# Expert tiles with eight buffers, places worked out in one pass, padding written ahead, loads on two queues

### What is the reference?

```python
t = h.reshape(b * s, d)                                  # 9280 tokens x 128
probs = softmax(t @ gate_W + gate_b)                     # 8 experts
idx, gw = argmax(probs), max(probs)
hid = gelu(einsum('nd,edf->enf', t, W1) + b1[:, None])   # FF = 512
out_all = einsum('enf,efd->end', hid, W2) + b2[:, None]
out = einsum('ne,end->nd', one_hot(idx, 8), out_all) * gw[:, None]
return x_with_attention + out                            # per token
```

### Which lines change?

The number of load buffers becomes eight (`TB`), in rooms that are free by then; the output buffers stay four (`OB`). The start row and expert of all 44 tiles come from one pass of VectorE over 44 x 8 values instead of one pass a tile. The padding is written after the routing of the last chunk but one, as 56 plain transfers of 128 rows from SyncE, seven behind each expert's rows, and the last chunk's scatters wait for them and write over the first of them; the 16 scatters of before are gone, and the regions are larger. The second weights and the second bias are loaded by ScalarE's queue, issued between the GELUs of the tiles.

```diff
+OB = 4
+TILE_WORDS = 1024 + 2 * ROW + D + 4
 MT = 256
 TOKENS = B * N
-REGION = TOKENS + MT
+PADS = (T + MT + 126) // 128
+REGION = TOKENS - T + 128 * PADS
 TILES = (TOKENS + E * (MT - 1)) // MT
-TILES += -TILES % 4
+TB = 8
...
+        trig_all = trig_buf[:, :, :, :, :].rearrange("p s a j k -> p (s a j k)")
+        places = [trig_all[:, TILE_WORDS * b:TILE_WORDS * b + TILE_WORDS] for b in range(5)]
+        places += [trig_w[:, TILE_WORDS * b:TILE_WORDS * b + TILE_WORDS] for b in range(2)]
+        places += [qk_room[:, 0:TILE_WORDS]]
...
-        tail_ids = sb("tail_ids", [128, TB, 2], I32)
+        tail_out = [attn_flat[:, 2048 + MT * b:2048 + MT * b + MT].rearrange("p (a d) -> p a d", a=2) for b in range(OB)]
+        tail_ids = sb("tail_ids", [128, OB, 2], I32)
...
+            sp.wait_ge(padded_at, 1)
+            for e in range(E):
+                start = sp.value_load(pad_start[0:1, e:e + 1], min_val=0, max_val=E * REGION - 128 * PADS)
+                for u in range(PADS):
+                    sp.dma_start(expert_rows[bass.ds(start + 128 * u, 128)], pad_rows[:, :]).then_inc(padded, 16)
...
-                sp.wait_ge(tile_at, k + 1)
-                take_waits(sp, sp_waited)
-                start = sp.value_load(where_i[0:1, b, 0:1], min_val=0, max_val=E * REGION)
-                e = sp.value_load(where_i[0:1, b, 1:2], min_val=0, max_val=E - 1)
+                start = sp.value_load(where_i[0:1, of_tile(k), 0:1].rearrange("p a b -> p (a b)"), min_val=0, max_val=E * REGION)
+                e = sp.value_load(where_i[0:1, of_tile(k), 1:2].rearrange("p a b -> p (a b)"), min_val=0, max_val=E - 1)
                 loaded = tile_loaded[b]
                 sp.dma_start(tail_w[b][:, 0:FF], W1[bass.ds(e, 1)].rearrange("e d f -> d (e f)")).then_inc(loaded, 16)
-                sp.dma_start(tail_w[b][:, FF:].rearrange("p (k d) -> p k d", k=FC),
-                             W2[bass.ds(e, 1)].rearrange("e (k p) d -> p (e k) d", p=128)).then_inc(loaded, 16)
                 sp.dma_start(tail_b1[b], b1_cols[bass.ds(e, 1)].rearrange("e p k -> p (e k)")).then_inc(loaded, 16)
-                sp.dma_start(tail_b2[b], b2[bass.ds(e, 1)].to_broadcast([128, D])).then_inc(loaded, 16)
-                if first:
-                    sp.wait_ge(routed, 80 * CHUNKS + 16 * 2 * E)
+                if first and k == 0:
+                    sp.wait_ge(routed, 80 * CHUNKS)
                 sp.dma_start(tail_rows[b], expert_rows[bass.ds(start, MT)].rearrange("(a p) c -> p a c", a=2)
                              ).then_inc(loaded, 16)
+            sp.wait_ge(tile_at, 2)
+            take_waits(sp, sp_waited)
             for b in range(TB):
                 load_tile(b, b, True)
             with sp.Fori(1, TILES // TB) as i:
                 for b in range(TB):
                     load_tile(TB * i + b, b, False)
-            for b in range(TB):
-                sp.wait_ge(stored[b], 32 * (TILES // TB))
+            for b in range(TILES % TB):
+                load_tile(TILES - TILES % TB + b, b, False)
+            for b in range(OB):
+                sp.wait_ge(stored[b], 32 * (TILES // OB))
...
+                    if isinstance(c, int) and c == CHUNKS - 1:
+                        pool.wait_ge(padded, 16 * E * PADS)
+                        take_waits(pool, pool_waited)
...
-            pool.wait_ge(padded_at, 1)
-            for a in range(2):
-                for e in range(E):
-                    nc.gpsimd.indirect_dma_start(
-                        out=expert_rows, out_offset=bass.IndirectOffsetOnAxis(ap=pad_index[:, a, e:e + 1], axis=0),
-                        in_=pad_rows[:, :], in_offset=None).then_inc(routed, 16)
...
+                    if isinstance(c, int) and c == CHUNKS - 2:
+                        need(dve, r_dve, ROUTE_DVE, "run", c)
+                        v.tensor_copy(pad_start[:, :], run[0:1]).then_inc(padded_at, 1)
...
-            def place_tile(k, b):
-
-                at = 6 + E + PLACE * k
-                dve.wait_ge(place, at)
-                v.tensor_scalar(tile_no[:, :], tile_no[:, :], 1.0, None, ALU.add).then_inc(place, 1)
-                dve.wait_ge(place, at + 1)
-                v.tensor_scalar(past[:, :], cum[:, :], tile_no[:, 0:1], None, ALU.is_le).then_inc(place, 1)
-                dve.wait_ge(place, at + 2)
-                v.tensor_reduce(where[:, 0:1], past[:, :], AX, ALU.add).then_inc(place, 1)
-                v.tensor_tensor(past_cum[:, :], past[:, :], cum[:, :], ALU.mult).then_inc(place, 1)
-                dve.wait_ge(place, at + 4)
-                v.tensor_reduce(where[:, 1:2], past_cum[:, :], AX, ALU.max).then_inc(place, 1)
-                v.tensor_scalar(where[:, 3:4], where[:, 0:1], float(E - 1), None, ALU.min).then_inc(place, 1)
-                dve.wait_ge(place, at + 6)
-                v.tensor_tensor(where[:, 1:2], tile_no[:, :], where[:, 1:2], ALU.subtract).then_inc(place, 1)
-                v.tensor_scalar(where[:, 2:3], where[:, 0:1], float(REGION), None, ALU.mult).then_inc(place, 1)
-                dve.wait_ge(place, at + 8)
-                v.scalar_tensor_tensor(out=where[:, 2:3], in0=where[:, 1:2], scalar=float(MT), in1=where[:, 2:3],
-                                       op0=ALU.mult, op1=ALU.add).then_inc(place, 1)
-                dve.wait_ge(place, at + 9)
-                v.tensor_scalar(where_i[:, b, :], where[:, 2:4], float(E * REGION), None, ALU.min).then_inc(tile_at, 1)
-                v.memset(past_cum[:, 0:1], 0.0).then_inc(place, 1)
+            at = 3 + E
+            cum_of = cum[:, :].unsqueeze(1).to_broadcast([1, TILES, E])
+            dve.wait_ge(place, at)
+            v.tensor_tensor(past[:, :, :], cum_of, tile_no[:, :].unsqueeze(2).to_broadcast([1, TILES, E]),
+                            ALU.is_le).then_inc(place, 1)
+            dve.wait_ge(place, at + 1)
+            v.tensor_reduce(where[:, 0], past[:, :, :], AX, ALU.add).then_inc(place, 1)
+            v.tensor_tensor(past_cum[:, :, :], past[:, :, :], cum_of, ALU.mult).then_inc(place, 1)
+            dve.wait_ge(place, at + 3)
+            v.tensor_reduce(where[:, 1], past_cum[:, :, :], AX, ALU.max).then_inc(place, 1)
+            v.tensor_scalar(where[:, 3], where[:, 0], float(E - 1), None, ALU.min).then_inc(place, 1)
+            v.tensor_scalar(where[:, 2], where[:, 0], float(REGION), None, ALU.mult).then_inc(place, 1)
+            dve.wait_ge(place, at + 6)
+            v.tensor_tensor(where[:, 1], tile_no[:, :], where[:, 1], ALU.subtract).then_inc(place, 1)
+            dve.wait_ge(place, at + 7)
+            v.scalar_tensor_tensor(out=where[:, 2], in0=where[:, 1], scalar=float(MT), in1=where[:, 2],
+                                   op0=ALU.mult, op1=ALU.add).then_inc(place, 1)
+            dve.wait_ge(place, at + 8)
+            v.tensor_scalar(where_i[:, :, 0], where[:, 2], float(E * REGION), None, ALU.min).then_inc(tile_at, 1)
+            v.tensor_copy(where_i[:, :, 1], where[:, 3]).then_inc(tile_at, 1)
...
-                if not isinstance(k, int):
-                    dve.wait_ge(stored[b], 32 // TB * (k - b))
-                v.tensor_copy(tail_ids[:, b], tail_rows[b][:, :, 2 * D + 1]).then_inc(tile_ids, 1)
+                if not isinstance(k, int) or k >= OB:
+                    dve.wait_ge(stored[b % OB], stores_until(k, b))
+                v.tensor_copy(tail_ids[:, b % OB], tail_rows[b][:, :, 2 * D + 1]).then_inc(tile_ids, 1)
...
+            def load_second(k, b, first):
+
+                if not first:
+                    act.wait_ge(tile_done, k - TB + 1)
+                    take_waits(act, act_waited)
+                e = act.value_load(where_i[0:1, of_tile(k), 1:2].rearrange("p a b -> p (a b)"), min_val=0, max_val=E - 1)
+                act.dma_start(tail_w[b][:, FF:].rearrange("p (k d) -> p k d", k=FC),
+                              W2[bass.ds(e, 1)].rearrange("e (k p) d -> p (e k) d", p=128)).then_inc(tile_w2[b], 16)
+                act.dma_start(tail_b2[b], b2[bass.ds(e, 1)].to_broadcast([128, D])).then_inc(tile_w2[b], 16)
+
+            act.wait_ge(tile_at, 2)
+            take_waits(act, act_waited)
+            for b in range(TB):
+                load_second(b, b, True)
             for b in range(TB):
                 gelu(b, b, b < 2)
-            with act.Fori(1, TILES // TB) as i:
+                if b >= 2:
+                    load_second(TB + b - 2, b - 2, False)
+            with act.Fori(1, TILES // TB - 1) as i:
                 for b in range(TB):
                     gelu(TB * i + b, b, False)
+                    load_second(TB * i + TB + b - 2, (b - 2) % TB, False)
+            for k in range(TILES // TB * TB - TB, TILES):
+                gelu(k, k % TB, False)
+                if k + TB - 2 < TILES:
+                    load_second(k + TB - 2, (k - 2) % TB, False)
...
                 pe.wait_ge(tile_gelu, FC * (k + 1))
+                pe.wait_ge(tile_w2[b], loads_of_tile(k, b, 32))
```

(96 more changed lines are left out.)

### What does the profiler show before the change?

How to read it: one execution, slowest core, us unless ns; L and a number is a source line. 1 busy time by engine, 2 the same in 40 slices (tenths; PEclk the granted TensorE clock), 3 DMA queues, 4 the chain that set the end, 5 groups by cost and what they waited for, 6 DMA issues and landing times.

```text
span 3059.2 us, 56400 instructions
## 1 busy us (share of the span) xinstructions
PE 2235.1 (73%) x20869; PEld 1478.9 (48%) x20869; DVE 2028.9 (66%) x4750; ACT 1675.9 (55%) x1520; POOL 573.6 (19%) x499
## 2 busy tenths in 40 slices
PE   3678787877787878777777878787878767454776
PEld 3435454545454535454545444454545344334665
DVE  2487787776858585858585868686777865332443
ACT  0276566665656575656574747565666656111332
POOL 0011030302121111212121212030303020103333
PEclk6687887878888787979787878787878868657998
DMA  7412030303030303030303021111301000005564
GB/s 96 51 16 32 13 43 13 43 13 44 13 44 5 45 8 47 9 48 9 48 9 47 9 36 21 27 30 15 42 13 21 1 9 1 8 4 155 156 167 110
DMA packets 159188, 116.34 MB, mean 38 GB/s; under 512 B 39703, under 2 KB 149207, under 8 KB 158928
## 3 DMA queue, kind: packets, MB, share of 16 engines
q1 hardware_dynamic: 143760, 95.97, 20.1%
q0 software_dynamic: 15104, 16.57, 2.0%
q10 hardware_dynamic: 64, 0.20, 0.0%
HBM read 95.64 MB, written 17.74 MB: 37 GB/s over the span
## 4 chain that ended last, share of the span: by engine, by line
PE 40%; DVE 21%; issue 13%; ACT 11%; POOL 5%; DMA 5%; SPq 4%; DVEq 0%; ACTq 0%; POOLq 0%
PE psum L1346 7%; ACT trig_buf L1102 6%; PE psum L1281 6%; DVE kbuf L763 5%; PE psum L1455 5%; PE psum L1469 4%; DVE m L830 3%; POOL rstd L504 3%; DMA trig_buf<-expert_rows 3%; ACT trig_buf L1169 3%; PE psum L1301 2%; PE psum L1570 2%; DVE kbuf L771 2%; PE psum L1266 2%; DVE bn L691 2%
## 5 line engine op out<-in xcount | busy, mean ns | idle before, releaser
L1102 ACT ACTIVATE trig_buf<-kbuf 128x2320 f32<-128x2320 int16 x512 | 1067.7, 2135 | 140.8 <-PE psum L1346 109.1
L1346 PE MATMUL psum<-trig_buf,trig_w 128*32 128x290 f32 x8192 | 689.0, 464 | 140.3 <-ACT trig_buf L1102 94.0
L763 DVE TENSOR_SCALAR kbuf<-x2T,lut_s,lut_b 128x580 int16<-128x580 f32 x1024 | 553.6, 602 | 51.6 <-issue 44.7
L1346 PEld LDWEIGHTS psum<-trig_buf,trig_w 128*32 128x32 f32 x8192 | 236.1, 119 | 445.7 <-ACT trig_buf L1102 189.8
L773 DVE TENSOR_SCALAR kbuf<-kbuf 128x4640 int16<-128x4640 int16 x256 | 350.7, 1370 | 8.8
L1281 PE MATMUL psum<-patches,patch_w 96*128 96x143 f32 x1024 | 265.0, 426 | 50.5 <-DMA patches<-in_x_dram 39.9
L1281 PEld LDWEIGHTS psum<-patches,patch_w 96*128 96x128 f32 x1024 | 229.9, 264 | 83.8 <-DMA patches<-in_x_dram 45.0
L501 POOL TENSOR_SCALAR ve<-mv 116x5 f32<-116x5 f32 x80 | 29.7, 372 | 1166.6 <-DVE mv L696 1166.6
L1169 ACT ACTIVATE trig_buf<-psum 73x1160 f32<-73x1160 f32 (+1 forms) x128 | 145.1, 1134 | 188.4 <-PE psum L1455 188.2
L830 DVE TENSOR_REDUCE m<-psum 73x8 f32<-73x1160 f32 (+1 forms) x128 | 173.7, 1357 | 93.9 <-PE psum L1437 93.9
L1455 PE MATMUL psum<-qk_room 32*73 32x145 f32 (+1 forms) x2048 | 151.9, 439 | 112.5 <-ACT trig_buf L1169 110.0
(11 more groups left out here) (281 smaller groups left out, 3459.6 us busy)
## 6 DMA issues: line engine op xcount, KB each, us to landing
patches<-in_x_dram SPq DMA_DIRECT2D x192, 143.0 KB, 4.4
patches<-in_x_dram SPq DMA_DIRECT2D x192, 142.3 KB, 6.0
trig_buf<-in_L_ffn_W_dram SPq DMA_DIRECT2D x88, 256.0 KB, 3.3
trig_buf<-expert_rows SPq DMA_DIRECT2D x44, 258.0 KB, 3.8
trig_buf<-in_L_ffn_b_dram SPq DMA_DIRECT2D x44, 64.0 KB, 3.5
out_dram<-attn_room,tail_ids POOLq DMA_INDIRECT x88, 3.9
expert_rows<-rows,row_index POOLq DMA_INDIRECT x80, 4.4
trig_buf<-b_cols SPq DMA_DIRECT2D x44, 2.0 KB, 3.3
```

The source lines that it names most:

```text
L763: i = v.tensor_scalar(kbuf[:, b, 1, j], x2T[:, :], lut_s[:, n:n + 1], lut_b[:, n:n + 1], ALU.mult, ALU.add)
L1102: a.activation(trig_buf[:, g % 2, cs], kbuf[:, g % KB, cs], ACT.Sin, bias=MINUS_PI, scale=FROM_LUT).then_inc(t_act, 1)
L1346: i = mm(acc_ps[32 * j:32 * j + 32, half, 0:HALF], trig_w[:, at:at + 32], trig_buf[:, g % 2, cs, j, HALF * half:HALF * half + HALF], start ...
```

### How fast was the old version?

| what | value |
|---|---|
| median of three runs | 3065.7 us (3063.1 to 3066.38) |
| the profiled execution's own time | 3060.95 us |
| its span | 3059.2 us |
| busy over the span: TensorE, VectorE, ScalarE, GpSimd | 73%, 66%, 55%, 19% |
| from 2620.00 to 2747.00 us: TensorE busy, granted clock, DMA share | 67.76 us, 0.56, 0.02 |
| from 2747.00 to 2780.60 us: the same | 0.00 us, 0.50, 0.34 |
| from 2860.00 to 2940.00 us: the same | 55.39 us, 0.91, 0.58 |
| scatters of routed rows, of outputs: median from issue to landing | 4.4 us, 3.9 us |

### What happened to the run time?

Run time went down by 3.0%.

The changed kernel takes 2974.85 us (median of four runs, 2973.15 to 2978.41) against 3066.04 us (median of four, 3063.1 to 3075.36): 91 us less, ratio 0.9698, 95% interval 0.9672 to 0.9724. The profiled execution took 2978.41 us, the longest of the four, and its span is 2976.7 us. The kernel before was profiled in an execution shorter than its other four (3060.95 us), so the two traces differ by 82.5 us and not by 91.

A forecast was written before the change was run, and what follows sets the result against it. The prediction took padding scatters and then late loads of rows to bound the kernel after the last routing. 19 us from the padding and 58 us from the tiles made 77 us, giving 2989 us, range 2969 to 3010.

The forecast's parts named there:

- Which side: Whole kernel: forecast as faster with chance 0.97, same 0.01, slower 0.02.
- the ring of loads: Tiles after the last routing: the chain is mostly late-issued loads of a tile's rows, 269 us for 44 tiles, 6.1 each.
- The time of the tiles: 44 tiles after the last routing: 211 us instead of 269, a gain of 58 us, at 4.6 us a tile.
- the ring of four output buffers: Tile outputs, the next limit after TensorE: 7.5 to 9.3 us per two tiles, upper end taken, 4.6 us a tile.
- TensorE's own pace: Tile loop once loads run ahead: 1.9, 1.95 and 0.4 us for the transposes, 4.25 us a tile.
- the fill: Start and end of the 44 tiles: 9 us to fill and drain, added to 202 us.
- TensorE's clock: Tile loop: TensorE's work was priced at the high clock, 4.25 us a tile, with no separate gain for the clock.
- The padding: After the last routing: padding moved ahead, first read at about 2758.8 us instead of 2777.73, 19 us off the path.
- The places in one pass: Tile loop: places known at once help loads run ahead; the pass runs beside the last scatters and adds nothing.
- the second queue: Tile loop: two of SyncE's five issues a tile go to ScalarE, helping loads run ahead; no size of its own.
- The stages ahead: Before the last routing: the change acts only after it; padding transfers run beside a stage with DMA share 0.02.
- The other side: Tile outputs: crowded DMA engines stretch scatter landings to 10.5 us, 44 tiles take 308 us, kernel about 3090; slower 0.02.

### Why the time came out near the forecast, and which steps failed

**The main cause.** Eight load buffers take the loads of the expert tiles off the chain of waits that sets their pace. With four buffers a tile's rows could be loaded only when the tile four places ahead was done, so that the load of 3.5 to 5.0 us, the transposes, the second product, the last additions and SyncE's issue stood in one ring; its turn took 10.7 to 13.6 us and brought two tiles. With the whole change but four load buffers the kernel took 3027.34 us instead of 2974.85, and in the traces a tile took 5.10 us instead of 3.95. With all loads on SyncE's queue in both, four buffers took 3044.02 us and eight 2975.49; the 44 tiles went from 251.8 to 177.5 us, 74 us, where the whole change gained 85 us from the first tile's addition to the last one's.

**Which side, and the ring of loads.** The forecast took the late loads of rows as what bounded the tiles, and eight buffers as the end of that. Both held: in the changed kernel TensorE is busy 164 of 170 us, where before it stood idle for 66 of 256.

**The time of the tiles: the right limit, mis-sized.** From the moment the first rows may be read to the last tile's addition the forecast had 211 us instead of 269; the traces show 189, a gain of 80 us and not of 58. Two errors stand behind this, and they pull against each other.

The larger one is the pace, forecast at 4.6 us a tile and measured at 3.95. The forecast took the ring of four output buffers as the next limit, and it is: with eight output buffers the kernel took 2961.73 us, VectorE's 88.6 us of waits for output scatters vanished and a tile went from 3.95 to 3.68 us. But the term for a scatter's landing was put at the longest value of before, 5.8 us, and it was 4.2 to 5.2 us in 13 of the 16 turns of that ring in the chain of waits. From 2825.78 to 2883.74 us seven turns took 8.3 us on average, 4.14 us a tile, and not 9.3. TensorE's own pace was put at 4.25 us, the sum of three durations of the trace; with that as a floor 3.95 us could not have been reached. The records of neighbouring groups of matmuls overlap, and with nothing in its way TensorE needed 3.68 us. The trace of before has this already: from one hidden product's start at 2901.97 us to the next one's at 2905.74 all three groups take 3.77 us.

The smaller one is the fill. The forecast gave 9 us to fill and drain; from the first rows to the first tile's addition alone it was 19.5 us, 13.9 before.

**TensorE's clock.** The forecast priced TensorE's work at the high clock, so its 211 us hold what the clock gives back, though it named only late loads as the loss of before. The tiles' matmuls took 190 us of TensorE before and 164 after, with granted clocks of 0.89 and 1.00. That is not yet 26 us of gain: with four load buffers and the rest of the change the clock was 0.98 and TensorE was busy for 172 us, and the 44 tiles still took 219 us, since they waited for rows.

**The padding: the right sign, too large.** It was put at 19 us, as if the first rows could be read when the last scatter of routed rows had landed after 4.4 us. That scatter took 6.95 us, and the rows could be read 16.3 us sooner after the last count of rows than before. Of this the first tile gave 5.6 us back, mostly because its rows took 7.46 us from issue to landing, where before TensorE began 2.75 us after their issue; so its addition came 10.7 us sooner. What stretches the two transfers is what the change puts beside them, the loads for eight tiles. With ScalarE's share of those loads held back they took 4.65 and 5.87 us, but the time stayed at 2974.82 us, since the held loads delayed the next tiles. With the padding put back behind the last routing the rows could be read 20.7 us later than in the changed kernel, but the kernel took only 12.5 us more, 2987.39 us.

**The places in one pass, and the second queue.** The forecast named both among the causes that let loads run ahead. With four load buffers and all loads on SyncE, which leaves only the pass of the change in the loop, the tiles took 251.8 us against 255.0 before; that is 3 us, less than the 17 us between that kernel's fastest and slowest run, so no gain of the pass is shown. Two of the five loads on ScalarE's queue are worth 17 us with four buffers (3044.02 against 3027.34 us) and nothing with eight: with all loads issued by SyncE the kernel took 2975.49 us.

**The stages ahead.** The forecast took them as unchanged. In the profiled run of the changed kernel the last count of rows came 13.5 us later than before, which hides part of the gain from the last count on, 96 us. The padding transfers are not the reason: 12.7 of these 13.5 us are there before the first of them can go, and with none of them the last count still came at 2754.6 us. In the traces of the seven kernels with the change, whose work ahead is otherwise the same, it came between 2749.3 and 2760.4 us. In the changed kernel's trace three chunks took 163.3 to 163.4 us where most take about 160.5, the first of them at a granted clock of TensorE of 0.78 where the same chunk had 0.83 before; the traces of the six other kernels with the change have none to three such chunks. What brings that about from run to run stays open, and with one trace of the kernel before, at 2746.9 us, it is not shown that the change has no part in it.

**The other side.** The forecast's price for crowded DMA engines, about 3090 us, is a rough sum: by its own terms it is 3086 us without and 3095 us with the time to fill and drain. The landings of 10.5 us that it needs did not come; in the turns of the ring of output buffers they took 4.2 to 5.7 us.

So the forecast came near by errors that partly cancel: 22 us too little for the tiles, 3 us too much for the start, and 13.5 us of late stages in the profiled run that it did not have. 77 + 22 - 3 - 13.5 is 82.5 us, the difference of the two profiled spans. That in these traces the last two make up for most of the first is luck; at the median 14 us of error were left.

### What carries over to other kernels?

When a loop is bounded by loads that wait for a buffer, write the ring out: the wait, the issue, the landing, the work until the buffer is free, divided by the tiles that one turn brings; more buffers divide the same turn by more, while faster issue only shortens one term of it and stops paying once the ring is off the path (here 17 us with four buffers and none with eight). Then write out the next ring (here the output buffers with their scatters) with its usual landing, not its longest, and take the pace of an engine from a stretch in which it runs without a gap, not from a sum of its groups (3.77 us, and not 4.25, in the trace of before). Work that is moved out of a gap is worth less than the gap when other transfers have to go through it too: here 12.5 us for a gap of 20.7.

### What did the runs show of the hardware?

Scatters of 116 rows of 258 words landed in about 4.4 us at the median before; the last one took 6.95 us beside the loads of eight tiles, and 4.65 us with ScalarE's share of those held back; an output scatter beside a delayed fill took 8.70 us, at a DMA share of 0.97 and 289 GB/s. With eight output buffers the DMA engines moved 269 GB/s at a share of 0.90 beside a TensorE without a gap. In the kernel before, a second product took 3.47 us of the chain after TensorE had waited 2.9 us for rows (granted clock 0.50 from 2900 to 2902 us), and 1.80 us in the turn before (1.00 from 2886 to 2890 us). The time from the start to the last count varied by 11 us between the traces of seven kernels with nearly the same work ahead.
